# One of W2's four column blocks is turned on chip in place of its trip over DRAM

## The edit

The last column block (`AGAIN = 3`) is not sent over DRAM. For its four tiles the mixing product takes the staged tile as the weights and the Hadamard matrix as the moving operand, and the result is turned once more by TensorE (`turn_again`) with a stride of 16 columns, staged by ScalarE, and folded. Its four folds are now the first ones. Blocks 0 to 2 are all read back from SyncE's queue, after the turns of q; block 0's read was on ScalarE's queue. The loads of the second W1/W3 chunk move ahead of the turns of q, the norm of the first chunk moves into the mixing loop, and VectorE takes the stores of all four low halves of z (`store_low_z`), where ScalarE had three of them.

```diff
+    AGAIN = KC - 1
-    FOLDS = [(0, 0), (0, 1), (1, 0), (1, 1), (0, 2), (1, 2), (0, 3), (1, 3)] + [
-        (dc, n) for dc in (2, 3) for n in range(4)]
+    FOLDS = [(dc, n) for dc in range(AGAIN, KC) for n in range(4)] + [(dc, n) for dc in range(AGAIN) for n in range(4)]
+    NA = 4 * (KC - AGAIN)
...
@@ SyncE
-            for w in range(2):
-                load_w13(0, w)
+            for j in range(2):
+                for w in range(2):
+                    load_w13(j, w)
             for u in range(NQ):
                 turn_q(0, u)
-            read_mixed(1)
-            for w in range(2):
-                load_w13(1, w)
-            read_mixed(2)
-            read_mixed(3)
+            for dc in range(AGAIN):
+                read_mixed(dc)
...
@@ TensorE
-                nc.tensor.matmul(ps_g[:, t % 2, :], had[:], stage[t % 2], start=True, stop=True).then_inc(w2_mixed, 1)
+                if t // 4 < AGAIN:
+                    last = nc.tensor.matmul(ps_g[:, t % 2, :], had[:], stage[t % 2], start=True, stop=True)
+                else:
+
+                    for k in range(4):
+                        last = nc.tensor.matmul(ps_g[:, t % 2, k * P:(k + 1) * P], cols(stage[t % 2], k * P, P), had[:],
+                                                start=True, stop=True)
+                last.then_inc(w2_mixed, 1)
+
+            def turn_again(f):
+                if f < NA:
+                    dc, n = FOLDS[f]
+                    pe.wait_ge(w2_stored, 4 * dc + 4)
+                    pe.wait_ge(w2_staged, HC + f - 1)
+                    for k in range(4):
+                        last = nc.tensor.transpose(
+                            ps_d[:, f % 2, k * P:(k + 1) * P],
+                            y1[dc][:, 4 * n + k::HC], eye32[:])
+                    last.then_inc(w2_turned, 1)
...
-            for g in range(4):
-                product(0, g)
+            product(0, 0)
+            product(0, 1)
+            turn_again(0)
+            product(0, 2)
+            turn_again(1)
+            product(0, 3)
             fold_w2(0)
+            turn_again(2)
             product(0, 4)
             fold_w2(1)
+            side_product(0, 0)
             product(0, 5)
-            side_product(0, 0)
+            turn_again(3)
+            fold_w2(2)
             side_product(0, 1)
             product(0, 6)
-            fold_w2(2)
+            turn_again(4)
+            fold_w2(3)
             product(0, 7)
+            turn_again(5)
+            fold_w2(4)
             side_product(0, 2)
-            fold_w2(3)
             product(0, 8)
+            turn_again(6)
+            fold_w2(5)
             side_product(0, 3)
...
@@ ScalarE
-                for s in range(2 if i < TI - 1 else 1):
-                    act.wait_ge((zhi_turned, zlo_turned)[s], i + 1)
-                    nc.scalar.copy(zt[:, s * KC:(s + 1) * KC, i * P:(i + 1) * P],
-                                   blocks(z_turn(ps_d, s))).then_inc(zt_stored, 1)
+                act.wait_ge(zhi_turned, i + 1)
+                nc.scalar.copy(zt[:, 0:KC, i * P:(i + 1) * P], blocks(z_turn(ps_d, 0))).then_inc(zt_stored, 1)
...
+                if t == 13:
+                    norm_w13(0, junk_first)
+            def stage_again(f):
+                if f < NA:
+                    stage_w2(HC + f)
+
             store_w2(HC - 1)
-            write_mixed(3)
-            norm_w13(0, junk_first)
+            stage_again(0)
+            stage_again(1)
             place_w2(0)
+            stage_again(2)
+            high_w13(0)
             place_w2(1)
-            high_w13(0)
             scale_side(0, 0)
+            stage_again(3)
+            place_w2(2)
             scale_side(0, 1)
...
@@ VectorE
+            def store_low_z(i):
+                dve.wait_ge(zlo_turned, i + 1)
+                nc.vector.tensor_copy(zt[:, KC:2 * KC, i * P:(i + 1) * P], blocks(z_turn(ps_d, 1))).then_inc(zlo_stored, 1)
...
             last_first_z(2)
+            store_low_z(0)
             last_first_z(3)
+            low_w13(1)
...
             low_z(0, 3)
+            store_low_z(1)
+            store_low_z(2)
             scales_w13(2)
-            store_last_z()
+            store_low_z(3)
```

More of the change, by code:

```diff
@@ L70, in xattn_ffn @@
     w13_rows = [w.rearrange("(q l) d -> l q d", l=HC) for w in (w1, w3)]
-    mixed_dram = nc.dram_tensor("w2_mixed_dram", [KC, H, P], F32, kind="Internal").ap()
+    mixed_dram = nc.dram_tensor("w2_mixed_dram", [AGAIN, H, P], F32, kind="Internal").ap()
     with ExitStack() as stack:
@@ L138, in xattn_ffn @@
         stage = [cols(h_lo_f32, k * 512, 512) for k in range(2)]
-        y1 = [cols(h_hi_f32, dc * 2048, 2048) for dc in range(2)] + [
-            w2s[:, 10 + 4 * r:14 + 4 * r, :].rearrange("p c n -> p (c n)") for r in range(2)]
+        y1 = [w2s[:, 10 + 4 * r:14 + 4 * r, :].rearrange("p c n -> p (c n)") for r in range(2)] + [
+            cols(h_hi_f32, r * 2048, 2048) for r in range(2)]
         y2 = [cols(y, 0, 2048).rearrange("p (n k) -> p n k", n=4)
-              for y in (cols(h_lo_f32, 1024, 2048), cols(x_sb, TI * D, 2048))] + [
-            w13_f32[:, 4 * r:4 * r + 4, 512:1024] for r in range(2)]
+              for y in (cols(h_lo_f32, 1024, 2048), cols(x_sb, TI * D, 2048))] + [w13_f32[:, 0:4, 512:1024]]
         z_hl = hid[:].rearrange("p k n -> p (k n)").bitcast(F16).rearrange("p (k n) -> p k n", k=2)
@@ L167, in xattn_ffn @@
         z_in = [sem(f"z_in{k}") for k in range(2)]
-        perm_out = [sem(f"perm_out{dc}") for dc in range(KC)]
-        perm_in = [sem(f"perm_in{dc}") for dc in range(KC)]
+        perm_out = [sem(f"perm_out{dc}") for dc in range(AGAIN)]
+        perm_in = [sem(f"perm_in{dc}") for dc in range(AGAIN)]
         y_out = [sem(f"y_out{i}") for i in range(TI)]
@@ L186, in xattn_ffn @@
         last_zlo = sem("last_zlo")
-        last_stored = sem("last_stored")
+        zlo_stored = sem("zlo_stored")
         out_ready = sem("out_ready")
@@ L273, in load_x @@
                     if b == 1:
-                        sp.wait_ge(w2_folded, 2 * KC)
+                        sp.wait_ge(w2_folded, NA + 2 * KC)
                     elif b > 1:
@@ L316, in read_mixed @@
                 sp.wait_ge(perm_out[dc], 16)
-                if dc >= 2:
-                    sp.wait_ge(w2_turned, 4 * (dc - 1))
+                if dc == 2:
+                    sp.wait_ge(w2_turned, 4)
                 sp.dma_start(y2[dc], mixed_dram[dc].rearrange("(q n k) d -> q n (k d)", n=KC, k=KC)).then_inc(
@@ L395, in mix_w2 @@
                     pe.wait_ge(w2_stored, t - 1)
-                nc.tensor.matmul(ps_g[:, t % 2, :], had[:], stage[t % 2], start=True, stop=True).then_inc(w2_mixed, 1)
+                if t // 4 < AGAIN:
[15 more added lines that the diff above has]
+                    last.then_inc(w2_turned, 1)
             def fold_w2(f):
                 dc, n = FOLDS[f]
-                if n == 0:
+                if f < NA:
+                    pe.wait_ge(w2_staged, HC + f + 1)
+                elif n == 0:
                     pe.wait_ge(perm_in[dc], 16)
@@ L405, in fold_w2 @@
                     pe.wait_ge(w2_placed, f - 1)
-                nc.tensor.matmul(ps_u[:, f % 2, :], had2[:], y2[dc][:, n, :],
+                nc.tensor.matmul(ps_u[:, f % 2, :], had2[:], stage[f % 2] if f < NA else y2[dc][:, n, :],
                                  start=True, stop=True).then_inc(w2_folded, 1)
@@ L412, in turn_first_z @@
                         pe.wait_ge(zhi_done, i + 1)
-                        pe.wait_ge(*((zt_stored, 2 * i) if i else (eye_in, 16)))
-                    elif i < 2:
-                        pe.wait_ge(first_zlo, i + 1)
-                    else:
-                        pe.wait_ge(last_zlo, i - 1)
+                        pe.wait_ge(*((zt_stored, i) if i else (eye_in, 16)))
+                    else:
+                        pe.wait_ge(*((first_zlo, i + 1) if i < 2 else (last_zlo, i - 1)))
+                        if i:
+                            pe.wait_ge(zlo_stored, i)
                     for c in range(KC):
@@ L465, in gate_phase @@
                 if b == 0:
-                    pe.wait_ge(zt_stored, 2 * TI - 1)
-                    pe.wait_ge(last_stored, 1)
+                    pe.wait_ge(zt_stored, TI)
+                    pe.wait_ge(zlo_stored, TI)
                     pe.wait_ge(side_scaled, KC)
@@ L529, in _ @@
             mix_w2(HC - 1)
-            for g in range(4):
-                product(0, g)
+            product(0, 0)
[4 more added lines that the diff above has]
+            product(0, 3)
             fold_w2(0)
+            turn_again(2)
             product(0, 4)
             fold_w2(1)
+            side_product(0, 0)
             product(0, 5)
-            side_product(0, 0)
+            turn_again(3)
+            fold_w2(2)
             side_product(0, 1)
             product(0, 6)
-            fold_w2(2)
+            turn_again(4)
+            fold_w2(3)
             product(0, 7)
```

(76 more changed lines are left out.)

## What the kernel has to compute

```python
x = x + xattn(layernorm(x), ctx)   # fp8 quantise-dequantise of both, blocks of 128, then x_q @ ctx_q^T
h = layernorm(x)
hidden = silu(h @ W1.T) * (h @ W3.T)          # [4, 512, 2048]
hidden = fwht(hidden)                         # Walsh-Hadamard over 2048, / sqrt(2048)
x = x + hidden @ W2.T                         # W2 is [512, 2048]
```

## Baseline

| what | value |
|---|---|
| median of three runs | 606.04 us |
| the profiled execution, own time | 605.77 us |
| its span in the profile | 604.0 us |
| TensorE busy | 563.8 us, 93% of the span |
| VectorE busy | 350.7 us, 58% |
| ScalarE busy | 209.5 us, 35% |
| mean granted TensorE clock, share of full speed | 0.983 |
| TensorE busy, 40 to 60 us | 11.33 of 20.00 us, granted clock 0.83 |
| TensorE busy, 170 to 600 us | 427.36 of 430.00 us, granted clock 1.00 |

### Its profile

One profiled execution on the slowest core, in us unless ns is written; L12 is line 12 of the kernel. 1 busy time (PEld: TensorE's weight loads), 2 busy tenths in 40 slices (PEclk: granted clock), 3 DMA queues, 4 the chain that ended last, 5 costly groups with the idle time before them and its releaser, 6 DMA issues.

```text
span 604.0 us, 7095 instructions
## 1 busy us (share of the span) xinstructions
PE 563.8 (93%) x2530; PEld 254.7 (42%) x2530; DVE 350.7 (58%) x815; ACT 209.5 (35%) x381; POOL 120.0 (20%) x105
## 2 busy tenths in 40 slices
PE   2876799979799999999999999999999999999997
PEld 1532344434344444444444444444444444444443
DVE  6995699577888748776774058776751122222100
ACT  1766967966583302232212011332230022222000
POOL 1763524122204206250000025420000000000000
PEclk9898999979899999999999999999999999999999
DMA  8998969987700341030004021000013000000000
GB/s 288 279 235 275 320 138 175 218 208 158 148 1 26 71 123 26 18 95 2 1 1 104 18 94 29 17 18 2 0 36 81 24 0 1 1 1 1 18 18 35
DMA packets 87764, 49.91 MB, mean 83 GB/s; under 512 B 65713, under 2 KB 74161, under 8 KB 87473
## 3 DMA queue, kind: packets, MB, share of 16 engines
q1 hardware_dynamic: 79328, 44.22, 28.6%
q10 hardware_dynamic: 8400, 5.24, 3.3%
HBM read 25.33 MB, written 8.39 MB: 56 GB/s over the span
## 4 chain that ended last, share of the span: by engine, by line
PE 74%; DVE 9%; DMA 6%; ACT 5%; issue 3%; SPq 2%; POOL 0%; ACTq 0%
PE ps_d L507 24%; PE ps_g L456 22%; PE ps_u L456 22%; DVE wn L1004 2%; PE ps_g L396 2%; DMA ring<-in_L_ffn_W_dram 2%; PE ps_x L436 2%; DMA h_lo<-w_mixed_dram 1%; PE ps_d L388 1%; DMA w<-in_L_ffn_W_dram 1%; SPq L294 1%; PE ps_u L406 1%; DVE x_sb L945 1%; DVE camax L863 1%; ACT mb L603 1%
## 5 line engine op out<-in xcount | busy, mean ns | idle before, releaser
L456 PE MATMUL ps_g<-zt,w 128*128 128x512 f16 x768 | 180.5, 386 | 10.2 <-DMA w<-wn 8.6
L456 PE MATMUL ps_u<-zt,w 128*128 128x512 f16 x768 | 176.6, 380 | 0.0
L507 PE MATMUL ps_d<-w2s,h_hi 128*128 128x512 f16 x512 | 152.3, 379 | 1.3 <-DVE x_sb L1064 1.3
L456 PEld LDWEIGHTS ps_g<-zt,w 128*128 128x128 f16 x768 | 75.6, 99 | 104.9 <-DMA w<-wn 10.8
L456 PEld LDWEIGHTS ps_u<-zt,w 128*128 128x128 f16 x768 | 75.3, 98 | 91.7 <-issue 1.6
L507 PE MATMUL ps_d<-w2s,h_lo 128*128 128x512 f16 x256 | 97.0, 379 | 0.0
L686 ACT CAST h_hi<-ps_d 128x512 f16<-128x512 f32 x64 | 37.3, 582 | 161.4 <-DVE ps_d L1017 161.4
L1017 DVE SCALAR_TENSOR_TENSOR ps_d<-hid,hid_sc,ps_u 128x512 f32<-128x512 f32 x64 | 48.1, 752 | 71.4 <-PE ps_u L456 58.7
L679 ACT ACTIVATE hid<-ps_g,silu_sc 128x512 f32<-128x512 f32 x64 | 43.6, 682 | 97.9 <-PE ps_g L456 97.9
L507 PEld LDWEIGHTS ps_d<-w2s,h_hi 128*128 128x128 f16 x512 | 49.9, 98 | 61.9 <-DVE x_sb L1064 1.8
L785 POOL TENSOR_TENSOR zb<-zb,mb 128x512 f32<-128x512 f32 x28 | 38.7, 1381 | 153.2 <-DVE mb L890 153.1
(11 more groups left out here) (106 smaller groups left out, 392.8 us busy)
## 6 DMA issues: line engine op xcount, KB each, us to landing
ring<-in_L_ffn_W_dram SPq DMA_DIRECT2D x32, 256.0 KB, 3.3
ctx_sb<-in_ctx_dram SPq DMA_DIRECT2D x16, 256.0 KB, 4.2
x_sb<-in_x_dram SPq DMA_DIRECT2D x16, 256.0 KB, 3.5
w<-in_L_ffn_W_dram SPq DMA_DIRECT2D x16, 256.0 KB, 7.1
out_dram<-x_sb SPq DMA_DIRECT2D x16, 256.0 KB, 2.0
w_mixed_dram<-h_hi ACTq DMA_DIRECT2D x2, 1024.0 KB, 5.5
w_mixed_dram<-w2s ACTq DMA_DIRECT2D x2, 1024.0 KB, 11.4
w<-w_mixed_dram SPq DMA_DIRECT2D x2, 1024.0 KB, 8.0
```

What stands on the lines that cost most here:

```text
L456: last = nc.tensor.matmul(bank, w13[:, w, wt, j * P:(j + 1) * P], zt[:, z, :], start=n == 0, stop=n == 3 * KC - 1)
L507: last = nc.tensor.matmul(ps_d[:, i % 2, :], ht[:, at:at + P], cols(w2s_f16, (2 * c + s) * D, D), start=n == 0, stop=n == 3 * HC - 1)
```

## Expected

From about 40 to 76 us, short waits between TensorE, ScalarE and VectorE around W2's DRAM trip, then ScalarE in the tail, were taken as the bound; 2 + 1.2 - 0.5 = 2.7 us less gave 603.3 us, range 599.8 to 606.8.

## Timing with the edit

New time over old: 0.9949, so faster.

The changed kernel takes 604.16 us (median of 19 runs, 601.54 to 606.93), the kernel before, run beside it, 606.81 us (19 runs). The ratio is 0.9949, 95% interval 0.993 to 0.9967: 0.5% faster, 2.65 us by the medians. The times in the table come from one profiled execution of each kernel.

The account below looks back on a forecast made before the run.

Parts of the forecast that it names:

- the sum: Whole kernel: 2 us from the read stall plus 1.2 from the tail, less 0.5 for new small waits, 2.7 us less.
- The first read back is what stops TensorE, and early folds remove that stall: W2's trip over DRAM: TensorE stands 3.51 us until 46.25; first four folds from the block turned on chip remove it.
- Block 0's read, issued near 44 us, takes 8.6 us, lands near 52.5 and lets only 2 us survive: SyncE's queue after the turns of q: fold 4 holds back product 8; about 2 us of the 3.5 survive as gain.
- The norm of W1/W3 chunk 0, 1.6 us, delays product 0 and is absorbed: Mixing: the norm moves in, lengthens it by 1.6 us and delays product 0, absorbed by the later wait for the read.
- The extra stagings fall into ScalarE's idle time: ScalarE near 46 us: four extra stagings of 0.6 us fall into its idle time.
- VectorE's stores of three low halves save 1.2 us: Tail, where ScalarE is the chain copying z out of PSUM: three low halves go to VectorE, saving about 1.2 us.
- The gate phase starts about 3 us earlier: End of the tail: the first gate product starts about 3 us before 76.00.
- Its later waits keep their size: Gate phase: W1/W3's chunks come earlier too, so later waits such as 3.41 us before 126.61 keep their size.
- The way to the other side: Block 0's read takes 12 us, product 8 comes 1 us later, a gate wait grows, clock drops: 609.5 us; slower 0.12.

## Review

### Why the prediction was right

The main cause of the outcome is that the first four folds (products of the mixed W2 with the second Hadamard matrix) get data that needs no read from DRAM. The first of them run from 43.25 us on, in time that TensorE spent idle before (3.51 us waiting for the first read, until 46.25). The products of the first batch come in between, and VectorE's additions of them no longer queue behind a fold that waits. Between its first and its last addition VectorE waited 5.94 us before and 0.75 after. The last addition ends at 59.91 us in place of 64.47, and the first gate product starts at 71.89 in place of 76.00.

That order alone doesn't do it is shown for three orders with every block over DRAM: with the products moved ahead of the waiting folds the kernel took 1.0035, 1.0011 and 1.0027 times the time of before. With the block turned on chip, and neither the later read nor the moved stores, it took 0.9965 (0.9945 to 0.9985), clear of all three; the last two (0.999 to 1.0032 and 1.0007 to 1.0047) had the late scales as well. The moved loads, norm and scales of W1/W3 were still in that kernel. One of the waits that went, 1.22 us of the 5.94, belongs to the scales and not to the block; no run gives their share with the block in place. Every block over DRAM with the later read was not tried. With the 1 MB write and 1 MB read put back as unused traffic the kernel took 0.9959 (0.9938 to 0.9979), and the first gate product moved by 0.84 us: the bytes are not the main cause. TensorE's clock has a part that no run separates: from 45 to 50 us, behind the wait, the granted clock was 0.50 before and 1.00 after, and from 55 to 60 it was 1.00 before and 0.68 after.

The forecast was 603.3 us; 604.16 was measured, and 2.65 us less by the medians against the 2.7 of the sum. The mechanism was right, but that the sum was nearly exact is luck. In the traces the additions gained 4.56 us, the tail behind them lost 0.45 and the gate phase lost 1.31, which leaves 2.80; the sum had 2 gained, 1.2 gained and 0.5 lost.

- *The first read back is what stops TensorE, and early folds remove that stall: right.* No idle time for a read is left at the first folds.
- *Block 0's read, issued near 44 us, takes 8.6 us, lands near 52.5 and lets only 2 us survive: mis-sized.* It was issued at 42.70 and took 5.1 us, and fold 4 at 49.83 didn't wait. The additions end 4.56 us earlier, not 2. The 8.6 us had been read from a read that shared the queues with the turns of q (DMA transposes of quantised rows, which the products of the first batch need).
- *Not seen at all:* the early read had slowed those turns, 6.6 us in the median against 4.2 once it stood behind them. The forecast held the later read for a cost; in the traces it is a gain. With the read early again the first gate product came 1.76 us later. By the times alone, 0.9966 (0.9949 to 0.9982) against 0.9949 (0.993 to 0.9967), the two are not told apart.
- *The norm of W1/W3 chunk 0, 1.6 us, delays product 0 and is absorbed: near enough.* Product 0 started 0.67 us later. The wait for the read that was to absorb it was gone; the 0.67 us are inside the 4.56.
- *The extra stagings fall into ScalarE's idle time: not quite.* The fourth early fold waited 0.69 us for one of them.
- *VectorE's stores of three low halves save 1.2 us: mis-sized.* With them on ScalarE again the first gate product came 0.35 us later, at 72.24, and the last wait of the gate phase ended at 152.65 against 152.71; the ratio was 0.9975 (0.9954 to 0.9995), which doesn't exclude more. ScalarE's copies are the chain when it has them, as forecast. With them on VectorE the chain moves to GpSimd and VectorE: TensorE waited 1.14 us at 68.57 for VectorE's copy of a low half. From the last addition to the first gate product the stretch takes 11.98 us, 11.53 before. The forecast had taken what one copy costs from 0.84 us for a pair and 0.64 for a single one; three times that difference is 0.6 us, so the 1.2 didn't follow from its own figures.
- *The gate phase starts about 3 us earlier: too little,* it was 4.11.
- *Its later waits keep their size: wrong, and this cancelled the rest.* They grew from 8.60 to 9.75 us, and of 4.11 us only 2.80 were left at 152.71. One load of a W1/W3 chunk in the chain took 4.34 us in place of 3.28. From the first gate product to the last wait's end it is 80.06 to 82.27 us in six kernels with the block turned on chip and 79.16 to 79.51 in four without, so the loss comes with the block or with what moved beside it. It isn't the ctx loads behind the chunk load: with these issued seven chunks later it still took 4.25 us. The cause is open.
- *The way to the other side: did not come.* Block 0's read took 5.1 us and not 12, product 8 ran at 50.91 and not later than 54.77, and slow products in the gate phase were there before and after alike (5.30 us for twelve at 126.61, and at 122.81).

### What to carry to other kernels

When part of a round trip over DRAM can be done on the chip, take the part whose results are used first: its worth here was the work that it supplied while the reads were under way, more than the bytes it spared. Ask of each large read what small, urgent transfers it shares the queues with; standing behind them on their own queue, it may cost nothing and free them. A start moved earlier by some 4 us in one phase is not the gain of the kernel: follow it to the last wait.

### What was not expected of the hardware

- A 1 MB read on ScalarE's queue lengthened the turns of q on SyncE's queue from 4.2 to 6.6 us in the median of four, single ones to 9.0. In six kernels with that read ahead of the turns the medians were 6.2 to 9.5 us and the longest turn 11.3; in four with it behind them, 3.3 to 4.8. In the kernel before, the side products stood behind a wait of 3.5 us on the first fold, which hid it.
- The same load of a 256 KB chunk took 3.0 to 3.9 us in four kernels and 4.2 to 6.3 us in six, though the issues around it on its queue are alike. No run explains it.
- In the changed kernel one of the low halves of W1/W3 on VectorE took 1.755 us in place of 0.743, at 52.9, while GpSimd was at work on its additions (3.15 us for two, 1.27 for a single one at 50.21). Whether one caused the other was not tried.
